# Layer 0's second feed-forward product in rows, first feed-forward products of high and low parts

## The chip, the core and the metric

The kernel runs on one core of a Trainium2 chip. The metric is the device time of one execution in microseconds (us). Five engines work in order, each through its own list of instructions, and wait for each other on semaphores: TensorE (PE in the profile, with its weight loads as PEld), VectorE (DVE), ScalarE (ACT), GpSimd (POOL) and SyncE (SP), which here only issues transfers. SBUF is the memory that all of them read; PSUM holds what TensorE writes, in eight banks of 128 x 512 float32.

## The reference, cut to what matters

A sequence of four layers on 128 batches of 64 tokens with 128 features, in float32.

```python
# layer 0 (x is the query, ctx gives keys and values; 16 heads of 8; mask j < i)
x = layer_norm(x + attention(x, ctx) @ Wo + bo, ln1_g, ln1_b)
x = layer_norm(x + relu(x @ W1 + b1) @ W2 + b2, ln2_g, ln2_b)
# layer 1 (16 heads of 8, no mask)
x = x + attention(x, ctx) @ Wo + bo
x = x + gelu(x @ W1 + b1) @ W2 + b2
# layer 2: gate and routing by an agreement of text and pooled context, then
out = (fused - mu) / sqrt(var + eps) * gamma + beta
# layer 3: RMS norm, attention over ctx (16 heads of 64), residual
```

W1 is 128 x 512 and W2 512 x 128 in both feed-forward blocks.

## The kernel before

The 128 batches go in 16 groups of 8 (512 tokens; "group" below). Within a group every layer is a set of steps: `q.0`, `S.0.0`, `h.0.3`, `lnF.2` and so on, with the layer or the norm as the first number. Activations lie mostly as columns (features on the partitions, 512 tokens along the free axis).

What sets the order is a table written out by hand, `PLANS` (lines 52 to 374): for each engine, tokens `step@number`. There are five tables: for group 0, group 1, the middle groups (2 to 13), group 14 and group 15. `program` (line 419) adds `TURN` times the group to each number and sorts; so the numbers are sort keys, and steps of up to three or four groups interleave. Each engine then runs its list through `step`, with the semaphore waits of the code. `BANKS` says for each of the tiles in `TILES` which PSUM bank it takes in each group; `occupants` and `freed` derive from that which earlier tile must be emptied first.

The steps that matter here, for one group:

- Layer 0, norms. `o.0` (attention output, as rows: tokens on the partitions), `attout.0` (VectorE adds `xb`, the query plus bo, into `z[0]`), `stats.0`, `rstd.0` (GpSimd, L1211 and L1214), `z.0` (L1401, in place), `lnF.0` (four transposes to columns, L784), `ln_out.0` (ScalarE, scale and shift by the columns ln1_g and ln1_b into `x1T[0]`, L1093).
- Layer 0, feed-forward. `h.0.j` is a product of 128 x 128 of W1 with `x1T[0]`, 512 columns, in float32; `relu.j` evicts it into `hT[0]`; `f.0.j` adds a 128 x 128 block of W2 times `hT[0][j]`, 512 columns, float32, to one bank. `ffn.0` adds b2 and the residual into `x1T[0]` (columns); `lnT.1` transposes it back to rows, and `stats.1`, `rstd.1`, `z.1` read that bank; `lnF.1` and `ln_out.1` follow.
- Layer 1, feed-forward. The same with `attout.1` (into `x2T`), `h.1.j`, `gelu`, `f.1.j`, `ffn.1`; no norm.
- Layer 2. `ag`, `amax`, `route`, `gate_pre`, `gate`, `vis_route`, `fuse`, then `lnT.2`, `stats.2`, `rstd.2`, `z.2`, `y_gamma`, `y_beta`, `lnF.2`, `yn`, `yn_high`, `yn_low`.
- Layer 3. `k3.p`, `v3.b`, `q3.p` (8 each) are already products of high and low parts: a float32 matrix is split into a high part (rounded to float32r) and the rest, and three float32r products (`split_mm`: high by high, high by low, low by high) add up in one bank. Then `S3`, `shift3`, `PT3`, `O3`, `out3`.

Where all matmuls go through one helper they have one line: L775 for products, L784 for transposes. `S`, `O`, `S3` and `O3` use quadrants of the array; there are four of each in a group.

`room0` is shared: its halves are `Qm` and `Km` of layer 0, and all of it is later `hT[0]`. Weights are split at the start: ScalarE makes high parts and GpSimd low parts of wv3 and wq3 (1024 columns each, L1187), VectorE those of the rest, from a staging area in `Q3`.

Of the kernel before, what the change touches and what calls it, by code (L numbers as in the profile page):

```python
# [40 lines left out]

SPLIT = {"Wk0": 0, "Wk1": 128, "wk3": 256, "wv3": 1280, "wq3": 2304}
SPLIT_COLS = 3328
# [16 lines left out]
            k3.0@47.7038 v3.5@47.8346 lnF.0@49.2666 h.0.0@49.6616 h.0.2@50.6300 h.0.1@51.3697 f.0.0@51.6349  # L60
            h.0.3@53.7060 f.0.1@55.7402 f.0.2@56.8570 f.0.3@56.9451 v3.2@57.3867 lnT.1@58.5411 lnF.1@63.4254
            q.1@65.2031 S.1.0@65.5433 shift.1.0.3@66.1208 shift.1.0.0@66.6723 k3.5@67.5333 shift.1.0.1@68.9726
            shift.1.0.2@70.9232 v3.6@72.7421 k3.1@77.7189 PT.1.0.3@77.9647 PT.1.0.0@78.1573 PT.1.0.1@79.5369
            PT.1.0.2@80.0380 S.1.1@81.2070 shift.1.1.1@82.3234 shift.1.1.3@83.2682 shift.1.1.0@83.4502
            shift.1.1.2@86.3345 O.1.0@87.0144 PT.1.1.1@87.1879 PT.1.1.0@87.3286 PT.1.1.3@87.3984 PT.1.1.2@87.8689
            O.1.1@88.3121 o.1@89.6424 h.1.3@90.1382 h.1.0@90.2882 h.1.1@92.1638 h.1.2@92.3455 f.1.0@97.2596
            f.1.1@98.0677 f.1.2@98.5410 f.1.3@101.2150 k3.4@105.3820 ag@110.3410 k3.7@113.5220 gp@114.1320
            v3.4@115.8820 k3.3@116.5880 v3.7@116.6470 v3.1@117.1190 v3.0@119.6770 v3.3@119.8970 lnT.2@123.3730
            lnF.2@125.7290 q3.3@127.5660 q3.6@129.1610 q3.4@130.6100 q3.5@131.0950 q3.1@131.5740 q3.2@133.3160
            q3.7@137.5670 q3.0@137.6160 rows@138.2340 S3.0@138.9690 shift3.0.0@139.6870 S3.1@139.9590  # L70
            shift3.0.1@140.5950 shift3.1.1@143.8110 shift3.1.0@144.1230 PT3.0.0@144.3720 PT3.0.1@146.2250
            S3.2@146.3050 O3.0@148.4840 PT3.1.0@148.8260 shift3.2.1@149.7340 PT3.1.1@152.7200 S3.3@153.3430
            shift3.2.0@153.6090 out3.0@154.6540 shift3.3.0@154.6870 O3.1@158.5370 shift3.3.1@159.2370 PT3.2.0@159.6410
            PT3.2.1@161.6710 O3.2@166.0900 out3.1@167.0310 out3.2@168.7080 PT3.3.0@170.6680 PT3.3.1@173.1100
# [1494 lines left out]
```

## Time and profile before

| | |
|---|---|
| median of 3 runs | 1482.91 us (1477.45 to 1483.3) |
| span of the profiled execution | 1479.9 us |
| TensorE busy (matmul) | 1400.7 us, 95% |
| VectorE busy | 1069.0 us, 72% |
| ScalarE busy | 961.1 us, 65% |
| GpSimd busy | 504.4 us, 34% |
| mean granted clock of TensorE | 0.988 of full |

The span goes from the first to the last instruction of one execution. Busy times are unions over an engine's instructions, so engines overlap each other; matmuls are pipelined, and the duration of one reaches into the next. Some matmul records can be missing from a trace.

### The profile page before, as it was taken

The page shows a single profiled execution, that of the slowest core. Times are in us where ns is not written, and L with a number is a line of the kernel's source. Part 1 is how long each engine was busy: PE and PEld are TensorE (multiplying, and loading weights), DVE is VectorE, ACT ScalarE, POOL GpSimd, SP SyncE. Part 2 cuts the span into 40 slices and gives each one's busy share as a digit, 9 for nine tenths or more (in the row PEclk, how much of TensorE's full clock was granted, in tenths as well). Part 3 has the DMA queues.
Part 4 walks back from the last instruction along what each step waited for, and adds up shares of the span by engine and source line. Part 5 has one row for each costly group of instructions (what it writes and reads, how often), then busy time and mean ns, then how long its engine had stood idle before and what let it go on. Part 6 is the DMA issues. An engine that isn't in the chain of part 4 may idle for free.

```text
span 1479.9 us, 48812 instructions
## 1 busy us (share of the span) xinstructions
PE 1400.7 (95%) x20359; PEld 1034.4 (70%) x20359; DVE 1069.0 (72%) x2647; ACT 961.1 (65%) x1879; POOL 504.4 (34%) x539
## 2 busy tenths in 40 slices
...
DMA packets 27798, 20.01 MB, mean 14 GB/s; under 512 B 1088, under 2 KB 27200, under 8 KB 27328
## 3 DMA queue, kind: packets, MB, share of 16 engines
...
q14 instruction: 48, 0.39, 0.1%
...
## 4 chain that ended last, share of the span: by engine, by line
PE 77%; DVE 12%; ACT 4%; POOL 4%; issue 3%; DMA 0%; SPq 0%; POOLq 0%; DVEq 0%; ACTq 0%
PE bank L775 63%; PE bank L784 13%; ACT prob L1154 2%; DVE sums L1490 1%; POOL rstd L1214 1%; DVE z L1401 1%; ACT probT L1086 1%; POOL prob L1227 1%; DVE stats L1386 1%; DVE half_ctx L1355 1%; DVE negmax L1484 1%; POOL prob L1207 1%; DVE negmax L1336 1%; DVE aT L1362 1%; DVE amax L1414 1%
## 5 line engine op out<-in xcount | busy, mean ns | idle before, releaser
L1207 POOL TENSOR_TENSOR prob<-prob,rinv 128x512 f32<-128x512 f32 x256 | 261.5, 1043 | 327.2 <-DVE rinv L1343 326.6
L784 PE MATMUL bank<-cst,prob 128*128 128x128 f32 x1536 | 208.6, 276 | 12.0 <-POOL prob L1227 6.1
L1227 POOL TENSOR_TENSOR prob<-prob,rinv 128x512 f32<-128x512 f32 x128 | 132.6, 1043 | 222.6 <-DVE rinv L1494 222.1
L784 PEld LDWEIGHTS bank<-cst,prob 128*128 128x128 f32 x1536 | 172.6, 141 | 47.9 <-issue 37.6
L1086 ACT ACTIVATE probT<-bank 128x512 f32<-128x512 f32 x256 | 140.1, 602 | 97.5 <-PE bank L784 94.9
L1079 ACT ACTIVATE prob<-bank 128x512 f32<-128x512 f32 x256 | 141.8, 603 | 73.7 <-PE bank L775 73.4
L1336 DVE TENSOR_REDUCE negmax<-bank 128x8 bf16<-128x512 f32 x256 | 161.3, 682 | 35.7 <-PE bank L775 35.7
L1341 DVE TENSOR_REDUCE sums<-prob 128x8 f32<-128x512 f32 x256 | 167.4, 654 | 19.7 <-ACT prob L1079 19.2
L775 PE MATMUL bank<-negmax,ident_b 128*128 128x512 bf16 x384 | 125.4, 389 | 8.0 <-DVE negmax L1336 4.2
L1154 ACT ACTIVATE prob<-bank,rms_rows 128x256 f32<-128x256 f32 x256 | 105.9, 481 | 37.3 <-PE bank L775 37.3
L775 PEld LDWEIGHTS bank<-wt,Q 128*128 128x128 f32 x1024 | 121.7, 192 | 7.9 <-issue 5.9
L775 PE MATMUL bank<-room,wt 128*128 128x512 f32 x256 | 123.4, 603 | 0.0
L775 PE MATMUL bank<-wt,Q 128*128 128x128 f32 x1024 | 122.9, 276 | 0.0
L1211 POOL TENSOR_TENSOR var_eps<-mv,ln_eps 128x4 f32<-128x4 f32 x48 | 14.6, 305 | 286.3 <-DVE mv L1391 286.3
L1484 DVE TENSOR_REDUCE negmax<-bank 128x8 bf16<-128x512 f32 x128 | 82.7, 660 | 27.3 <-PE bank L775 27.2
L1490 DVE TENSOR_REDUCE sums<-prob 128x8 f32<-128x512 f32 x128 | 85.5, 668 | 19.1 <-ACT prob L1154 18.6
L1167 ACT ACTIVATE Q<-bank 128x512 f32<-128x512 f32 x128 | 75.2, 605 | 37.1 <-PE bank L775 36.9
L1131 ACT ACTIVATE K<-bank 128x512 f32<-128x512 f32 x128 | 74.5, 613 | 35.1 <-PE bank L775 35.0
L1162 ACT ACTIVATE prob3T<-bank 128x512 f32<-128x512 f32 x128 | 76.8, 608 | 27.5 <-PE bank L784 26.7
L1136 ACT ACTIVATE V<-bank 128x512 f32<-128x512 f32 x128 | 71.6, 604 | 30.4 <-PE bank L775 30.2
L775 PE MATMUL bank<-room 32*128 32x128 f32 x2048 | 72.9, 280 | 15.7 <-ACT prob L1079 10.5
L1355 DVE TENSOR_SCALAR half_ctx<-bank,cst,vec 128x126 f32<-128x126 f32 (+1 forms) x128 | 46.2, 403 | 57.3 <-PE bank L775 57.2
...
## 6 DMA issues: line engine op xcount, KB each, us to landing
...
wt<-in_weights SPq DMA_DIRECT2D x4, 128.0 KB, 10.3
...
```

The costliest lines, as they stand in the source:

```text
L775: return nc.tensor.matmul(o, lhsT, rhs, start=start, stop=stop, skip_group_check=True)
L784: last = nc.tensor.transpose(o[:, k * P:(k + 1) * P], src(k), ident)
L1079: nc.scalar.activation(prob[l][:, t].rearrange("p c k -> p (c k)"), bank(g, "S", l, u, t)[:, :], ACT.Exp, scale=SCALE8).then_inc(exp_ready ...
L1086: nc.scalar.activation(probT[:, t].rearrange("p s q -> p (s q)"), bank(g, "PT", l, u, t)[:, :], ACT.Identity).then_inc(probT_ready.sem, 1)
L1154: last = nc.scalar.activation(prob3[:, m % 2, :, i, :].rearrange("p (t e) k -> p t e k", e=2)[:, :, e, :], bank(g, "S3", m, e)[:, 256 * i: ...
L1162: nc.scalar.activation(prob3T[:, 4 * h:4 * h + 4, :].rearrange("p j q -> p (j q)"), bank(g, "PT3", m, h)[:, :], ACT.Identity).then_inc(pro ...
L1207: nc.gpsimd.tensor_tensor(pr, pr, ri, ALU.mult).then_inc(norm_ready.sem, 1)
L1227: nc.gpsimd.tensor_tensor(pr, pr, ri, ALU.mult).then_inc(norm3_ready.sem, 1)
L1336: nc.vector.tensor_reduce(negmax[l][:, t, :], bank(g, "S", l, u, t)[:, :].rearrange("p (c k) -> p c k", c=8), AX.X, ALU.max, negate=True). ...
L1341: nc.vector.tensor_reduce(sums[l][:, t, :], prob[l][:, t], AX.X, ALU.add).then_inc(sum_ready.sem, 1)
L1484: nc.vector.tensor_reduce(negmax3[:, m % 2, e, :], bank(g, "S3", m, e)[:, :].rearrange("p (c k) -> p c k", c=8), AX.X, ALU.max, negate=Tru ...
L1490: nc.vector.tensor_reduce(sums3[:, m % 2, 4 * h:4 * h + 4].rearrange("p j i -> p (j i)"), prob3[:, m % 2, 4 * h:4 * h + 4].rearrange("p j ...
```

## The change

- First feed-forward products (`h.0.j`, `h.1.j`) become `split_mm`: W1 of both layers is split at the start (GpSimd does the low part), the input is split by two new steps for each layer: `xh` on ScalarE (high part of `x1T[0]` or `x2T` into `h_high`) and `xl` on GpSimd (the rest into `h_low`). One pair of buffers serves both layers, so `xh` waits for the last `h` of the other layer.
- Layer 0's second product gives rows: `hT[0]` blocks of 128 tokens are the weights and W2 is the moving operand, 16 products of 128 columns. `ffn.0` adds the bank to `z[0]`, and `stats.1` and `z.1` read `z[0]`; `lnT.1` and its bank are gone. The residual in rows is made by a new step `res` on GpSimd: `z[0]` times ln1_g, plus ln1_b + b2_0, from constants in rows that are made at the start (two more columns to rows in `text_weights`).
- The tables of orders and banks are new. `TURN` is 85.718 instead of 89.4057.
- Small constants share tiles, gamma and beta take the place of Wv0 and Wv1 (the load waits for `low_v`), and a few waits are stated anew (`km.0`, the first `S3` of a group, `rms_rows`).

```diff
-for _n, _w in [("W1_0", 512), ("W2_0", 512), ("W1_1", 512), ("W2_1", 512), ("wo3", 1024)]:
+for _n, _w in [("W2_0", 512), ("W2_1", 512), ("wo3", 1024)]:
     WCOL[_n] = _at
     _at += _w
 WCOLS = _at
 
-SPLIT = {"Wk0": 0, "Wk1": 128, "wk3": 256, "wv3": 1280, "wq3": 2304}
-SPLIT_COLS = 3328
+SPLIT = {"Wk0": 0, "Wk1": 128, "wk3": 256, "wv3": 1280, "wq3": 2304, "W1_0": 3328, "W1_1": 3840}
+SPLIT_COLS = 4352
...
-TURN = 89.4057
+TURN = 85.718
...
+LEADER = {}
+for _kind, _index, _group in PROGRAM["PE"]:
+    LEADER.setdefault((_kind, _group), _index)
...
+        w_text, w_gate, gamma, beta = w("WtT"), w("WgtT"), w("Wv0"), w("Wv1")
...
+        h_high = sb("h_high", [P, TOK], F32R)
+        h_low = sb("h_low", [P, TOK], F32R)
...
-                    pe.wait_ge(*(ffn_ready(g, 0) if n == 1 else fused_ready(g)))
-                    src = x1T[0] if n == 1 else x2T
-                    transpose4(bank(g, "lnT", n), lambda k: src[:, k * P:(k + 1) * P]).then_inc(lnT_filled.sem, 1)
+                    pe.wait_ge(*fused_ready(g))
+                    transpose4(bank(g, "lnT", n), lambda k: x2T[:, k * P:(k + 1) * P]).then_inc(lnT_filled.sem, 1)
                 elif kind == "lnF":
                     n, = index
                     pe.wait_ge(*z_ready(g, n))
@@ -916,18 +901,27 @@
                 elif kind == "h":
                     l, j = index
                     if g == 0:
-                        pe.wait_ge(rest_loaded, REST)
-                    pe.wait_ge(*(ln_out(g, 0) if l == 0 else attout_ready(g, 1)))
-                    mm(bank(g, "h", l, j)[:, :], w(f"W1_{l}", j * P), (x1T[0] if l == 0 else x2T)[:, :])\
+                        pe.wait_ge(low_w1, 1)
+                    pe.wait_ge(*h_low_ready(g, l))
+                    split_mm(bank(g, "h", l, j)[:, :], w_split(f"W1_{l}", j * P), (h_high[:, :], h_low[:, :]))\
                         .then_inc(h_filled.sem, 1)
                 elif kind == "f":
                     l, j = index
+                    if g == 0:
+                        pe.wait_ge(rest_loaded, REST)
                     if j == 0:
                         for empty in freed(g, "f", l):
                             pe.wait_ge(*empty)
                     pe.wait_ge(*(relu_ready(g, j) if l == 0 else gelu_ready(g, part=j)))
-                    mm(bank(g, "f", l)[:, :], w(f"W2_{l}", j * P), hT[l][:, j, :], start=(j == 0), stop=(j == FT - 1))\
-                        .then_inc(ffn_step.sem, 1)
+                    if l == 0:
+
+                        for k in range(CH):
+                            last = mm(bank(g, "f", 0)[:, k * P:(k + 1) * P], hT[0][:, j, k * P:(k + 1) * P], w("W2_0", j * P),
+                                      start=(j == 0 and k == 0), stop=(j == FT - 1))
+                        last.then_inc(ffn_step.sem, 1)
+                    else:
+                        mm(bank(g, "f", 1)[:, :], w("W2_1", j * P), hT[1][:, j, :], start=(j == 0), stop=(j == FT - 1))\
+                            .then_inc(ffn_step.sem, 1)
...
-                    if m == 0:
+                    if (m,) == LEADER["S3", g]:
...
-                mm(text_bank[:, 3 * P:4 * P], bo_columns, ident, start=False).then_inc(text_filled, 1)
+                for i, columns in enumerate((bo_columns, g1_columns, b1_columns)):
+                    last = mm(rows_bank[:, i * P:(i + 1) * P], columns, ident, start=(i == 0))
+                last.then_inc(text_filled, 1)
...
+                elif kind == "xh":
+
+                    l, = index
+                    if l == 0:
+                        act.wait_ge(*ln_out(g, 0))
+                        if g:
+                            act.wait_ge(*last_h(g - 1, 1))
+                    else:
+                        act.wait_ge(*attout_ready(g, 1))
+                        act.wait_ge(*last_h(g, 0))
+                    nc.scalar.activation(h_high[:, :], (x1T[0], x2T)[l][:, :], ACT.Identity).then_inc(h_high_ready.sem, 1)
...
+            def last_h(g, l):
+                return max((h_filled(g, l, j) for j in range(FT)), key=lambda filled: filled[1])
...
+                        low_part("W1_0", high_w1, low_w1)
...
+                elif kind == "xl":
+                    l, = index
+                    pool.wait_ge(*h_high_ready(g, l))
+                    nc.gpsimd.tensor_tensor(h_low[:, :], (x1T[0], x2T)[l][:, :], h_high[:, :], ALU.subtract)\
+                        .then_inc(h_low_ready.sem, 1)
+                elif kind == "res":
+                    pool.wait_ge(*lnF_filled(g, 0))
+                    nc.gpsimd.tensor_tensor(z[0][:, :, :], z[0][:, :, :], g1_rows[:, :].unsqueeze(1).broadcast_to([P, CH, P]),
+                                            ALU.mult).then_inc(scaled_ready.sem, 1)
+                    pool.wait_ge(*scaled_ready(g))
+                    nc.gpsimd.tensor_tensor(z[0][:, :, :], z[0][:, :, :], b1_rows[:, :].unsqueeze(1).broadcast_to([P, CH, P]),
+                                            ALU.add).then_inc(residual_ready.sem, 1)
...
+                    if g and l == 0:
+                        dve.wait_ge(*ffn_step(g - 1, 0, FT - 1))
...
-                    src, dst = ((x1T[0], x1T[0]), (x2T, x1T[1]))[l]
-                    nc.vector.scalar_tensor_tensor(dst[:, :], bank(g, "f", l)[:, :], v(f"b2_{l}"), src[:, :], ALU.add, ALU.add)\
-                        .then_inc(ffn_ready.sem, 1)
+                    if l == 0:
+                        dve.wait_ge(*residual_ready(g))
+                        nc.vector.tensor_tensor(z[0][:, :, :], bank(g, "f", 0)[:, :].rearrange("p (c f) -> p c f", c=CH),
+                                                z[0][:, :, :], ALU.add).then_inc(ffn_ready.sem, 1)
+                    else:
+                        nc.vector.scalar_tensor_tensor(x1T[1][:, :], bank(g, "f", 1)[:, :], v("b2_1"), x2T[:, :],
+                                                       ALU.add, ALU.add).then_inc(ffn_ready.sem, 1)
                 elif kind == "stats":
                     n, = index
                     l = n // 2
-                    dve.wait_ge(*(lnT_filled(g, n) if n else attout_ready(g, 0)))
-                    rows = bank(g, "lnT", n)[:, :].rearrange("p (c f) -> p c f", c=CH) if n else z[0]
+                    dve.wait_ge(*(attout_ready(g, 0), ffn_ready(g, 0), lnT_filled(g, 2) if n == 2 else None)[n])
+                    rows = bank(g, "lnT", 2)[:, :].rearrange("p (c f) -> p c f", c=CH) if n == 2 else z[0]
...
-                        dve.wait_ge(*exp3_ready(g - 1, DUOS - 1, 1))
+                        dve.wait_ge(*exp3_ready.whole(g - 1))
```

By `BANKS`, the four tiles of `S.1.0` in a middle group follow in their banks, before: both tiles of `S3.0`, `k.1` and one tile of `S.0.0`; after: the first tile of `S3.0`, `k.1`, `q.1` and the first tile of `S.0.0`.

Of the orders, this is a part of a middle group's turn as the sorting gives it; the number in brackets is the group, counted from the one whose `lnT.2` it is.

```
TensorE before: ... ag(+1) O.0.1(+2) k3.5(+1) gp(+1) v3.3(+1) k3.0(+1) o.0(+2) v3.4 v3.7 k3.7 v3.5 k3.4 v3.1 k3.6(+1)
  lnT.2(+1) v3.0(+1) lnF.0(+2) gv(+2) cT(+3) xT(+3) h.0.* (+2) lnF.2(+1) f.0.*(+2) q3.3(+1) q.0(+3) k.0(+3) lnT.1(+2) ...
  ... S3.0(0) k.1(+1) shift.0.0.3(+2) shift3.0.0(0) shift.0.0.2(+2) shift.0.0.1(+2) shift3.0.1(0) S3.1(0) S.1.0(+1) ...
  ... O3.3(0) o.1(+1) PT.0.0.2(+2) v.0(+2) h.1.*(+1) ...
TensorE after: ... ag(+1) O.0.1(+2) gp(+1) q.0(+3) o.0(+2) k3.0 v3.5 k3.4 v3.4 k3.7 v3.1 k3.6 v3.2 k3.3 v3.6(+1) cT(+3)
  lnF.0(+2) lnT.2(+1) v3.3 v3.7 k3.5 v3.0(+1) h.0.*(+2) lnF.2(+1) f.0.0(+2) gv(+2) f.0.1 f.0.2 f.0.3(+2) k.0(+3) q3.2 ...
  ... S3.0(0) shift.0.0.0(+2) k.1(+1) shift3.0.0(0) S3.1(0) shift3.0.1(0) shift.0.0.2(+2) shift3.1.0(0) S.1.0(+1) ...
  ... o.1(+1) v.1(+2) PT.0.0.0(+2) S.0.1(+2) PT.0.0.2(+2) h.1.0 h.1.1(+1) ...
GpSimd after: ... norm.0.0.0(+2) xl.1(+1) norm.0.1.*(+2) rstd.0(+2) xl.0(+2) rstd.2(+1) xb(+3) res(+2) rstd.1(+2) rms(+1) ...
ScalarE after: ... route gate(+1) K3.0 K3.4 K3.7 V3.4 K3.6 V3.2 V3.1 K3.3 V3.5(+1) ln_out.0(+2) xh.0(+2) V3.6 V3.7 V3.0 V3.3(+1) relu ...
VectorE before: ... z.2 y_gamma yn(+1) gv(+2) xT(+3) yn_low y_beta(+1) ...
VectorE after: ... z.2 y_gamma yn y_beta yn_low(+1) c_low(+3) gv(+2) ffn.0(+2) stats.1(+2) km.0(+3) z.1(+2) ...
TensorE, group 0, after: xT cT q.0 k.0 v.0 k3.2 S.0.0 ...; before: xT cT q.0 k.0 vis v.0 v.1 S.0.0 ...
```

## Rows read from the trace of the kernel before

**Rows 1.** The page, part 1: busy time, share of the span, instructions.
```profile
PE 1400.7 (95%) x20359; PEld 1034.4 (70%) x20359; DVE 1069.0 (72%) x2647; ACT 961.1 (65%) x1879; POOL 504.4 (34%) x539
```
**Rows 2.** Busy time by stretch: PE, PEld, DVE, ACT, POOL; granted clock, DMA share, GB/s.
```profile
382.30:1083.50 701.20, 687.05 (x10184) 510.65 (x10181) 528.78 (x1304) 477.73 (x936) 250.33 (x264) 1.00 0.04 11
0.00:100.00 100.00, 68.17 (x671) 45.32 (x672) 59.90 (x163) 38.99 (x67) 30.48 (x37) 0.90 0.20 60
1345.80:1479.90 134.10, 116.43 (x1748) 89.00 (x1748) 72.47 (x181) 77.76 (x162) 32.26 (x36) 0.96 0.02 6
```
**Rows 3.** Line of `amax`, 380 to 1090: ns min/median/max, first and last start us.
```profile
L1414 DVE TENSOR_REDUCE amax<-bank x9: 690/692/692, 382.3 to 1083.5; 128x8 f32<-128x512 f32 x9
```
**Rows 4.** Waits of TensorE, 382.3 to 1083.5: us in total, times, longest.
```profile
PE bank L775 <- ACT prob L1079: 6.5, 8, 1.1
...
PE bank L784 <- DVE z L1401: 1.3, 6, 0.5
```
**Rows 5.** Groups of matmuls by shape, 382.3 to 1083.5: busy us, mean ns | idle.
```profile
L784 PE MATMUL bank<-cst,prob 128*128 128x128 f32 x768 | 102.6, 275 | 2.1 <-POOL prob L1227 2.1
L775 PE MATMUL bank<-room,wt 128*128 128x512 f32 x128 | 61.5, 604 | 0.0
```
**Rows 6.** Timeline of TensorE in one turn: start us, us, what, count (f.0, q3, out3, transposes, v.1, S.0.1).
```profile
661.97 3.60 PE L775 MATMUL bank<-room,wt 128*128 128x512 f32 x8
...
668.79 0.40 PE L775 MATMUL bank<-yn_high,w_high 128*128 128x512 f32 x1
...
671.31 0.40 PE L775 MATMUL bank<-yn_high,w_low 128*128 128x512 f32 x1
...
702.45 3.73 PE L775 MATMUL bank<-wt,Q 128*128 128x128 f32 x32
706.01 3.22 PE L784 MATMUL bank<-cst,prob 128*128 128x128 f32 x28
...
710.25 0.39 PE L775 MATMUL bank<-wv_high,c_high 128*128 128x256 f32 x1
...
711.07 0.60 PE L784 MATMUL bank<-cst,prob 128*128 128x128 f32 x4
...
720.60 0.40 PE L775 MATMUL bank<-causal_rows,causal_pick 32*128 32x256 bf16 x8
...
721.82 1.13 PE L775 MATMUL bank<-room,wt 128*128 128x512 f32 x2
```
**Rows 7.** Groups by shape, ScalarE, then GpSimd, 382.3 to 1083.5.
```profile
L1093 ACT ACTIVATE x1T<-bank,vec 128x512 f32<-128x512 f32 x8 | 6.2, 780 | 3.8 <-PE bank L784 3.8
L1118 ACT ACTIVATE yn_high<-ynT 128x512 fp32r<-128x512 f32 x8 | 5.0, 630 | 4.8 <-DVE ynT L1462 4.8
...
L1197 POOL TENSOR_TENSOR xb<-x_in,bo_rows 128x512 f32<-128x512 f32 x8 | 10.3, 1286 | 0.0
```
**Rows 8.** Single lines of the whole span: duration ns min/median/max, first and last start.
```profile
L1214 POOL TENSOR_TENSOR rstd<-var_eps,half x48: 1006/1007/1472, 45.6 to 1433.6; 128x4 f32<-128x4 f32 x48
L1401 DVE TENSOR_SCALAR z<-z,mv,rstd x64: 334/343/1281, 46.7 to 1355.6; 128x128 f32<-128x128 f32 x64
L1409 DVE TENSOR_TENSOR room<-x1T,gv x16: 680/683/1452, 111.6 to 1421.9; 128x512 f32<-128x512 f32 x16
```
**Rows 9.** Timelines around `lnF.2` of one turn: GpSimd, VectorE, TensorE.
```profile
657.84 1.01 POOL L1214 TENSOR_TENSOR rstd<-var_eps,half 128x4 f32<-128x4 f32 x1
...
658.95 1.36 DVE L1401 TENSOR_SCALAR z<-bank,mv,rstd 128x128 f32<-128x128 f32 x4 [1.47 <-POOL rstd L1214]
...
663.68 0.69 DVE L1466 TENSOR_TENSOR yn_low<-ynT,yn_high 128x512 fp32r<-128x512 f32 x1
...
661.53 0.60 PE L784 MATMUL bank<-cst,z 128*128 128x128 f32 x4
```
**Rows 10.** GpSimd at the start: the group of low parts, then the timeline.
```profile
L1187 POOL TENSOR_TENSOR w_low<-Q,w_high 128x1024 fp32r<-128x1024 f32 x2 | 4.7, 2373 | 3.2 <-ACT w_high L1075 3.2
...
24.31 4.04 POOL L1207 TENSOR_TENSOR prob<-prob,rinv 128x512 f32<-128x512 f32 x4 [1.03 <-DVE rinv L1343]
```

More of the change, by code:

```diff
@@ L60 @@
[L60 to L74, printed above, removed]
@@ new lines @@
+        "DVE": """
+            xT@-16.589 c_low@-7.941 km.0@1.946 vm.0@2.573 max.0.0.0@9.228 max.0.0.3@13.363 max.0.0.1@13.365
+            max.0.0.2@14.165 sum.0.0.0@15.437 sum.0.0.1@15.922 sum.0.0.2@18.141 max.0.1.0@18.579 max.0.1.2@18.580
+            sum.0.0.3@22.964 max.0.1.1@22.965 max.0.1.3@27.375 sum.0.1.2@28.673 sum.0.1.0@28.674 vis@29.824
+            sum.0.1.3@30.726 sum.0.1.1@31.585 vm.1@31.586 ctx.0.0@33.938 ctx.0.1@38.221 attout.0@38.222
+            stats.0@39.438 z.0@45.406 ffn.0@45.408 stats.1@48.180 gv@49.788 z.1@49.960 km.1@55.710 max.1.0.0@66.194
+            max.1.0.1@67.774 max.1.0.3@67.775 max.1.0.2@68.702 sum.1.0.1@69.573 sum.1.0.3@70.469 sum.1.0.0@70.925
+            max.1.1.1@73.164 sum.1.0.2@73.165 max.1.1.0@74.062 max.1.1.3@74.299 max.1.1.2@79.272 sum.1.1.1@79.273
+            sum.1.1.0@79.274 sum.1.1.2@79.743 sum.1.1.3@81.227 ctx.1.0@85.227 ctx.1.1@86.913 attout.1@88.290
+            ffn.1@94.944 agree@94.945 amax@104.297 gate_pre@109.543 vis_route@109.746 fuse@109.930 stats.2@110.320
+            z.2@111.081 y_gamma@111.618 yn@114.083 yn_low@114.084 y_beta@114.908 rms_own@122.412 max3.0.0@123.311
+            rms_rows@123.927 max3.0.1@124.113 max3.1.0@124.461 max3.1.1@126.463 sum3.0.0@129.581 sum3.0.1@131.068
+            max3.2.0@133.815 sum3.1.0@135.417 sum3.1.1@135.418 max3.2.1@135.561 max3.3.0@135.678 max3.3.1@135.679
+            sum3.3.1@146.579 sum3.2.0@151.885 sum3.2.1@152.763 sum3.3.0@158.881 out@195.260""",
```

605 lines of the change are left out of this document (295 added, 310 removed).

## The prediction

> **What bounds the kernel now.** I read the page first: TensorE is busy 95% of the span of 1479.9 us [rows 1]. An average hides stages, so the stretches come next [rows 2]: in the first 100 us TensorE works 68.2 us at a mean granted clock of 0.90, in the last 134.1 us it works 116.4, and from 382.3 to 1083.5 it is busy 98% of the time at the full clock. The one maximum per group, `amax`, gives the rhythm: 9 of them lie in that stretch, first and last at its ends, so a group costs 701.2 / 8 = 87.65 us [rows 3]. I call that a turn. The waits of TensorE in those 8 turns [rows 4] name what is idle: of 14.15 us (701.20 - 687.05), or 1.77 a turn, 6.5 us is a matmul of layer 1's scores held by the exponentials (0.81 a turn) and 1.3 us a transpose held by `z` (0.16). So the time is the sum of TensorE's work; another engine counts only where TensorE waits for it.
>
> **What TensorE's work changes by.** The busy time of one matmul overlaps its neighbour's, so I take the pitch: a run's length [rows 6] less one matmul's own time [rows 5], over the steps between. A float32 product of 512 columns is two instructions of (3.60 - 0.60) / 7 = 0.429 us, so 0.857. A product of high and low parts is three instructions; from 668.79 to 671.31 are 11 steps of 0.229, so 0.687. Float32 of 128 columns: (3.73 - 0.28) / 31 = 0.111 an instruction. A transpose: (3.22 - 0.28) / 27 = 0.109.
> First products: 8 a turn, 8 x (0.857 - 0.687) = 1.36 us less. `lnT.1` goes: 4 x 0.109 = 0.44 less. Layer 0's second product goes from 4 x 0.857 = 3.43 to 32 x 0.111 = 3.55 (16 products of two instructions): 0.12 more; the run that gives this pitch is out3, which changes its weights as often, so the loads are in it. Sum 1.68 us a turn, over 16 groups 26.9. A switch between whole-array and quadrant work may cost TensorE something too, but the turn keeps its 16 quadrant steps and has one adjacent pair of them instead of two: nothing, with 0.3 a turn as the bound, a quarter of the 1.22 us that `S.0.1` takes in all [rows 6].
>
> **What the other engines take on.** ScalarE gets two `xh` a turn, like `yn_high`, 0.63 us each [rows 7]; it is busy 477.7 / 8 = 59.7 us of a turn [rows 2], so 61. GpSimd gets two `xl` (half of a 1024-wide low part, 2.37 / 2 = 1.19 [rows 10]) and two passes of `res` (as `xb`, 1.29 [rows 7]): 5.0 us on 31.3 [rows 2]. Both stay far below a turn. VectorE's `ffn.0` changes operands, `z.1` and `stats.1` read SBUF: nothing. What counts are the two new hand-offs:
> - `h.0`. From the end of `lnF.0` on TensorE come 0.17 us until the last transpose is out (0.28 - 0.11), `ln_out` 0.78 [rows 7], `xh` 0.63, `xl` 1.19, and four crossings of 0.10 (the gap from `rstd`'s end to `z` [rows 9]): 3.2 us. In front of `h.0` TensorE now has `lnT.2` (0.44) and four products of layer 3 (2.75): 3.2. I take 0.1 us of wait a turn, bounds 0 to 0.6 (one eviction, timed as `xh`, ahead of `ln_out`).
> - `h.1`. `attout` (as `ln_out`), `xh`, `xl` and the same passages: 3.2 us. The cover is `v.1` (0.82), two tiles of transposes (0.87) and `S.0.1` (1.22) [rows 6]: 2.9. I take 0.3, bounds 0 to 0.6.
> Queued behind the waiting `xl.0` on GpSimd are `rstd.2`, `xb`, `res`; behind `xl.1` four norms of the next group; behind `xh` on ScalarE four evictions, or a `probT` and gelu. The input of `rstd.2` is there about when `xl.0` ends. `res` ends some 4 us after `rstd.2` (three operations of 1.29), while TensorE still has half the `h` and the second products (3.55), so `ffn.0` does not wait for it. `km.0` follows `ffn.0` on VectorE anyway, so its new wait is free, as are those for the last `h`, in `rms_rows` and of the first S3, all long past.
>
> **What the orders and banks do.** The numbers behind the @ are sort keys: the old table spaces groups by 89.41 where the trace has 87.65, so the new 85.72 is no time either. I read from the order only who follows whom. `S.1.0` reused a bank of `S3.0` whose last matmul stood two steps earlier; in the new table the holders of its banks are five or more steps back, so I take the 0.81 us as gone. `lnF.0` gets 7.3 us of other work behind `o.0` (ten products and `cT`) instead of 5.9 (eight and `lnT.2`), so its 0.16 goes too: 0.97 a turn, for 15 turns 14.6 us (bounds 0, and all 1.77, which is 26.6). The new waits take 0.4 x 15 = 6.0 (bounds 0 and 22, at 1.5 a turn, both hand-offs and the switches at their ends).
>
> **Head and end.** Group 0 is a chain, not a sum. GpSimd now makes a third low part of 2.37 us ahead of the first norm, before which it was idle for 1.03 [rows 10]: 1.3 late. Two more row constants ahead of `q.0` and `k3.2` ahead of `S.0.0` (0.69) add about as much, and the load of split weights is a third larger. I take 3 us, bounds 0 to 6. At the end `lnT.2` of the last group gets more cover, while `xh` and `xl` lengthen its chain: nothing, 3 either way.
>
> **Sum.** 1479.9 - 26.9 - 14.6 + 6.0 + 3.0 = 1447.4 us of span. The span lies 3.0 below the median of the three runs, 1482.91, so the median becomes 1450 us, 2.2% less. In the trace a turn would last 87.65 - 1.68 - 0.97 + 0.4 = 85.4.
>
> **Rivals.**
> 1. Rows in which VectorE and GpSimd hold each other. `rstd` takes 1.01 us, but 1.47 at most; `z` from SBUF 0.34, once 1.28; `agree` 0.68, once 1.45 [rows 8]. After `z.2` VectorE goes on to `y_gamma` and ends with `yn_low`, while GpSimd has done its `rstd` and stands idle [rows 9]; the change moves `y_beta` in between and gives GpSimd `xb` and both `res` there. If each of these three operations of VectorE (0.69 as `yn_low`) is held for one of 1.29, layer 3's queries come 3.9 us later. From the start of `lnF.2` to the end of `yn_low` it is 2.8 us today [rows 9], and TensorE will have `lnF.2`, the second products and `k.0` in front of them, 0.44 + 3.55 + 0.69 = 4.7; so 1.9 are covered, and 2.0 a turn would show, 0.7 where two are held. At 1.3 between these, 15 x 1.3 = 20 us come back: 1470.
> The Trainium skill has the reason in "SBUF — State Buffer", section "Who interferes with whom": VectorE and GpSimd share a pair of SBUF ports as an exclusive lock, and an operation of VectorE with two SBUF inputs blocks fully against one of GpSimd that reads SBUF. By that rule low parts and `res` on GpSimd speak against this change; the trace agrees, with 1.01 against 1.47 us.
> 2. The low part comes late, and the kernel gets slower. ScalarE must evict nine tiles between the gate and `ln_out.0`. If it is four behind (4 x 0.63 = 2.5 us) where `h.0` wants its input, and `xh.1` stands as far behind the exponentials, TensorE waits 5.0 a turn instead of 0.4: 1450 + 15 x 4.6 = 1519. From 1.5 us at each `h` on ((1.68 + 0.97 + 0.4) / 2) the gain is gone. Against it: ScalarE waited 3.8 / 8 = 0.5 us a turn for `lnF.0` [rows 7], so it is not behind today.
> 3. The order frees all waits and the hand-offs hide: 1479.9 - 26.9 - 26.6 + 3 + 3.0 = 1432.
> 4. The new order has other waits of the old size and the hand-offs cost 1.5 a turn: 1479.9 - 26.9 + 22 + 3 + 3.0 = 1481, no change.
>
> **Chances.** Forecast (1440 to 1462) 0.50; rival 3 (below 1440) 0.20; rival 1 (1462 to 1475) 0.18; rival 4 0.08; rival 2 0.04. A difference under 0.5% (1475.5 to 1490.3) is about what a measurement of this kernel cannot tell from no change. So faster 0.88, same 0.08, slower 0.04. The range leaves out rivals 2 and 4 and the lowest part of rival 3, and takes in the bounds of the head and of the single waits: 1428 to 1473.
>
> **What would show it.** A turn between `amax` and `amax` of 85.4 us; 24 matmuls at 0.229 in place of 16 at 0.429 for the first products; no score matmul that waits for an exponential; waits of TensorE for GpSimd's low part of a few tenths. Rival 1 shows as `y_gamma`, `y_beta`, `yn_low`, `res` or `xb` well above 0.69 and 1.29 us with layer 3's queries waiting for `yn_low`; rival 2 as waits for the low part above a microsecond. I am wrong if a turn is above 86.5 or below 84.3, or if the first 100 us hold clearly less of TensorE's work.

## The result, and the profile after

The changed kernel takes 1437.2 us (median of 4 runs, 1435.3 to 1440.8), the kernel before 1481.3 in the same job (4 runs, 1477.5 to 1483.3). The ratio is 0.971, with a 95% interval of 0.969 to 0.973: 2.9% less time. The forecast was 1450, its range 1428 to 1473.

The page's busy line and the stretches answer to [rows 1, 2]; columns as there.

```profile
PE 1371.4 (96%) x20811; PEld 1083.2 (76%) x20811; DVE 1080.1 (75%) x2651; ACT 981.3 (68%) x1912; POOL 591.7 (41%) x604
```
```profile
358.50:1046.50 688.00, 676.74 (x10419) 537.53 (x10414) 538.77 (x1306) 488.00 (x952) 294.52 (x296) 1.00 0.04 11
...
0.00:100.00 100.00, 73.43 (x769) 53.69 (x770) 66.00 (x180) 49.41 (x83) 39.66 (x44) 0.93 0.20 60
1308.30:1433.70 125.40, 111.47 (x1715) 87.77 (x1713) 70.03 (x178) 79.88 (x165) 36.83 (x40) 1.00 0.02 6
```

The line of `amax`, to set beside [rows 3]:

```profile
L1447 DVE TENSOR_REDUCE amax<-bank x9: 673/673/675, 358.5 to 1046.5; 128x8 f32<-128x512 f32 x9
```

TensorE is busy 29.3 us less (1400.7 - 1371.4) and idle 16.9 us less (79.2 to 62.3). Not all of the 29.3 is work: the new products and the missing transposes make 16 x 1.41 = 22.6 by their pitches (the table of the section on the prediction). Most of the rest can be TensorE's granted clock, which the prediction did not price. It was 0.988 of full on average before and is 0.995 now: 0.90 and 0.93 in the first 100 us, 0.96 and 1.00 in the last stretch. Short of the full clock were (1 - 0.988) x 1479.9 = 17.8 us before and (1 - 0.995) x 1433.7 = 7.2 now. As an estimate from these rows, up to 10.6 us of the gain are clock.

A turn now takes 688.0 / 8 = 86.00 us, against 87.65. Where the 46.2 us of span (1479.9 - 1433.7) went is read from the starts of the fourth and the twelfth `amax`. I call "head" the start of the fourth less three turns. It falls from 382.3 - 3 x 87.65 = 119.3 us to 358.5 - 3 x 86.00 = 100.5, by 18.8. Eleven turns to the twelfth give 18.2. What follows the twelfth is 9.2 shorter, 6.6 of that if four more turns gain as much (up to the sixteenth `amax` it is 4.2, behind it 5.0). Of the head's 18.8 only 7.9 are there at the first `amax` (114.3 to 106.4 us); the other 10.9 arise in the three intervals up to the fourth. So the turns brought about what the new TensorE work explains, and the first groups brought nearly 19 us where I had put a loss of 3.

The waits of TensorE in those 8 turns, as in [rows 4]: us in total, times, longest.

```profile
PE bank L761 <- DVE negmax L1517: 4.2, 8, 0.5
PE bank L761 <- ACT probT L1082: 1.8, 8, 0.2
...
PE bank L761 <- DVE aT L1391: 1.6, 8, 0.2
```

The scores' wait for an exponential and the transposes' wait for `z` are gone, and with them 0.26 us a turn of transposes that waited for `prob` (L1227 before). In their place stand one of `shift3` for a negated maximum (0.53 a turn) and one of `o.0` for the attention output (0.20). No wait for the low part is listed. The timelines say more. First the hand-off to `h.0` in one turn, ScalarE, GpSimd, then TensorE:

```profile
628.33 0.78 ACT L1089 ACTIVATE x1T<-bank,vec 128x512 f32<-128x512 f32 x1 [0.21 <-PE bank L770]
629.14 0.63 ACT L1101 ACTIVATE h_high<-x1T 128x512 fp32r<-128x512 f32 x1
629.85 1.29 POOL L1230 TENSOR_TENSOR h_low<-x1T,h_high 128x512 fp32r<-128x512 f32 x1 [3.78 <-ACT h_high L1101]
```
```profile
631.11 0.40 PE L761 MATMUL bank<-w_high,c_low 128*128 128x512 f32 x1
631.34 0.42 PE L761 MATMUL bank<-h_high,w_high 128*128 128x512 f32 x1
...
633.93 0.39 PE L761 MATMUL bank<-h_high,w_low 128*128 128x512 f32 x1
...
635.86 2.92 PE L761 MATMUL bank<-wt,room 128*128 128x128 f32 x24
...
655.90 0.60 PE L770 MATMUL bank<-cst,prob 128*128 128x128 f32 x4
656.34 0.38 PE L761 MATMUL bank<-negmax,ident_b 128*128 128x512 bf16 x1
...
688.15 0.66 PE L770 MATMUL bank<-cst,prob 128*128 128x128 f32 x4
688.79 0.47 PE L761 MATMUL bank<-h_high,w_high 128*128 128x512 f32 x1
```

`h.0` starts one pitch (0.23 us) behind the matmul ahead of it: no wait, though the low part ended at 631.14, just 0.20 earlier. So it is in all 8 turns (0.19 to 0.22). `h.1` is another matter. Four transposes normally hold TensorE for 0.44 us from start to start (655.90 to 656.34); the four ahead of `h.1` hold it for 0.64 (688.15 to 688.79). The end of the last one is modelled, reaches into the wait and hides it: `h.1` waits about 0.2 us in every turn, 0.14 to 0.15 us behind the low part's end, and the list of waits does not have it.

The pitches: `h.0` is 12 matmuls, 11 steps from 631.34 to 633.93, 0.235 each; rows of the second product (2.92 - 0.28) / 23 = 0.115 each.

Last, the two engines that share a port, the groups of VectorE by shape in those 8 turns (busy us, mean ns | idle):

```profile
L1485 DVE TENSOR_TENSOR y<-z,wt 128x512 f32<-128x512 f32 x8 | 11.9, 1482 | 0.8
...
L1489 DVE TENSOR_TENSOR y<-y,wt 128x512 f32<-128x512 f32 x8 | 8.3, 1036 | 0.0
...
L1499 DVE TENSOR_TENSOR yn_low<-ynT,yn_high 128x512 fp32r<-128x512 f32 x8 | 5.4, 679 | 0.0
```

`y_gamma` is held in every turn (1.48 us), `y_beta` for a part (1.04), `yn_low` not (0.68 as before): rival 1's mechanism is there. But in the turn of the timelines above `yn_low` ends at 637.74 and layer 3's queries start at 639.33, behind other work of TensorE. `lnF.2`, `yn_low` and the first query product:

```profile
634.17 0.60 PE L770 MATMUL bank<-cst,z 128*128 128x128 f32 x4
...
637.06 0.68 DVE L1499 TENSOR_TENSOR yn_low<-ynT,yn_high 128x512 fp32r<-128x512 f32 x1
...
639.33 0.39 PE L761 MATMUL bank<-yn_high,w_high 128*128 128x512 f32 x1
```

### The profile page after: what moved, and what is told of

It is laid out like the page before. It is cut to its first block, busy times and chain, and to the rows that moved or that the text cites. A ratio compares the mean times of both kernels' runs of the same rounds, so it can differ in the third digit from the quotient of the medians.

```text
span 1433.7 us, 49869 instructions
## 1 busy us (share of the span) xinstructions
PE 1371.4 (96%) x20811; PEld 1083.2 (76%) x20811; DVE 1080.1 (75%) x2651; ACT 981.3 (68%) x1912; POOL 591.7 (41%) x604
## 4 chain that ended last, share of the span: by engine, by line
PE 76%; DVE 12%; ACT 5%; issue 4%; POOL 2%; DMA 0%; SPq 0%; ACTq 0%; DVEq 0%; POOLq 0%
PE bank L761 64%; PE bank L770 12%; ACT probT L1082 2%; DVE negmax L1517 2%; DVE room L1347 1%; DVE sums L1370 1%; DVE half_ctx L1384 1%; ACT L1113 1%; ACT prob L1075 1%; DVE aT L1391 1%; DVE negmax L1365 1%; DVE x1T L1411 0%; POOL w_low L1197 0%; DVE amax L1447 0%; DVE y L1531 0%
## 5 line engine op out<-in xcount | busy, mean ns | idle before, releaser
L770 PE MATMUL bank<-cst,prob 128*128 128x128 f32 x1536 | 215.1, 276 | 3.4 <-POOL prob L1218 1.9
L1075 ACT ACTIVATE prob<-bank 128x512 f32<-128x512 f32 x256 | 144.9, 600 | 46.0 <-PE bank L761 45.7
L761 PE MATMUL bank<-negmax,ident_b 128*128 128x512 bf16 x384 | 134.5, 385 | 10.7 <-DVE negmax L1517 6.9
L1174 ACT ACTIVATE Q<-bank 128x512 f32<-128x512 f32 x128 | 71.8, 599 | 37.0 <-PE bank L761 36.7
L1153 ACT ACTIVATE Q<-bank 128x512 f32<-128x512 f32 x128 | 69.7, 603 | 24.6 <-PE bank L761 24.3
L761 PEld LDWEIGHTS bank<-prob3T,V 64*64 64x64 f32 x4096 | 67.5, 134 | 23.2 <-issue 21.4
L761 PE MATMUL bank<-prob3T,V 64*64 64x64 f32 x4096 | 76.1, 221 | 7.1 <-issue 3.7
L1169 ACT ACTIVATE prob3T<-bank 128x512 f32<-128x512 f32 x128 | 73.5, 605 | 10.5 <-PE bank L770 10.4
## 6 DMA issues: line engine op xcount, KB each, us to landing
Q<-in_split_weights SPq DMA_DIRECT2D x1, 2048.0 KB, 10.6
```

Of the source, the lines that this page charges most:

```text
L761: return nc.tensor.matmul(o, lhsT, rhs, start=start, stop=stop, skip_group_check=True)
L770: last = nc.tensor.transpose(o[:, k * P:(k + 1) * P], src(k), ident)
L1075: nc.scalar.activation(prob[l][:, t].rearrange("p c k -> p (c k)"), bank(g, "S", l, u, t)[:, :], ACT.Exp, scale=SCALE8).then_inc(exp_ready ...
```

## The experiments

Theory A: the time is TensorE's work plus its waits. The products give what their pitches say. The new order's worth is that it covers the hand-offs, and it re-arranges the first groups. Against it: (B) the products' gain went elsewhere and the new order alone made the difference, or the reverse, the products would have gained in any order; (C) VectorE and GpSimd holding each other still costs time; (D) the hand-offs have cover to spare, as the list of waits says. Ratios are to the kernel before, each from the runs of its own job; turn and head as above, from one profile each. no_res and the changed kernel, equal in time, have turns of 86.35 and 86.00, so less than 0.4 says nothing there; the heads of the four fastest kernels scatter from 98.5 to 101.8, so less than 3 says nothing there.

| kernel | ratio (95%) | median us | turn | head |
|---|---|---|---|---|
| before | 1 | 1481.3 | 87.65 | 119.3 |
| changed kernel | 0.971 (0.969 to 0.973) | 1437.2 | 86.00 | 100.5 |
| h_one_product | 0.984 (0.981 to 0.987) | 1460.6 | 87.68 | 102.6 |
| f_in_columns | 1.004 (1.001 to 1.007) | 1488.4 | 88.84 | 107.4 |
| f_in_columns_2 | 0.998 (0.997 to 1.000) | 1480.3 | 88.57 | 102.9 |
| order_only | 1.021 (1.018 to 1.024) | 1514.3 | 90.43 | 109.5 |
| order_only_2 | 1.009 (1.006 to 1.011) | 1495.1 | 89.52 | 107.1 |
| old_order | 1.042 (1.039 to 1.046) | 1544.9 | 90.96 | 126.8 |
| no_res | 0.972 (0.970 to 0.973) | 1438.5 | 86.35 | 98.5 |
| xl_twice | 1.001 (1.000 to 1.003) | 1481.5 | 88.94 | 102.9 |
| s10_first | 0.973 (0.971 to 0.975) | 1441.0 | 86.21 | 100.7 |
| xl1_on_vector | 0.973 (0.970 to 0.975) | 1441.4 | 86.51 | 101.8 |

**The products back, one at a time.**

```diff
-split_mm(bank(g, "h", l, j)[:, :], w_split(f"W1_{l}", j * P), (h_high[:, :], h_low[:, :]))\
+mm(bank(g, "h", l, j)[:, :], w_split(f"W1_{l}", j * P)[0].bitcast(F32), (x1T[0], x2T)[l][:, :])\
```

> The changed kernel, but the first feed-forward products are single float32 products again; high and low parts of their input are still made, and each product still waits for the low part. W1's low part is left out of the product. If the time follows TensorE's work, 8 products a turn cost 0.857 instead of 0.70 us: +1.3 a turn, +20 us over 16 groups, so 1457 us and a turn of 87.3. If the new products' gain had gone into other waits, it would stay within 4 us of 1437. The first 350 us tell of the head: if the new order made its gain, TensorE's idle time up to the fourth maximum stays near 31 us; if the products did, it goes to 42.

Measured 1460.6, 23 us above the changed kernel, and a turn of 87.68 (+1.68, where 1.3 was expected, within what the turns can tell). The products' gain is real and reaches the time. The head rises by 2.1 only, and TensorE's idle time up to the fourth `amax` is 30.2 us (31.2 in the changed kernel, 42.3 before), so the first products did not make the head's gain.

```diff
-last = mm(bank(g, "f", 0)[:, k * P:(k + 1) * P], hT[0][:, j, k * P:(k + 1) * P], w("W2_0", j * P),
+mm(bank(g, "f", l)[:, :], w(f"W2_{l}", j * P), hT[l][:, j, :], start=(j == 0), stop=(j == FT - 1))
...
+pe.wait_ge(*(ffn_ready(g, 0) if n == 1 else fused_ready(g)))
+src = x1T[0] if n == 1 else x2T
...
+nc.vector.scalar_tensor_tensor(dst[:, :], bank(g, "f", l)[:, :], v(f"b2_{l}"), src[:, :], ALU.add, ALU.add)
```

> The changed kernel with layer 0's second product in columns again: four products of 512 columns, the transposes of lnT.1 back in front of lnF.1 (in a bank of their own), no step res on GpSimd. TensorE's work alone: +0.44 for the transposes, -0.24 for the products (3.67 to 3.43), so +0.2 a turn and +3 us: 1440. The chain from the last product to lnF.1 grows by the transposes and two crossings, some 0.9 us; behind a cover that was laid out without it this shows as 0.5 to 1.5 a turn: 1448 to 1463 in all, and a first maximum 1 to 3 us later than 106.4. If rows only save the transposes, it stays at 1440.

A miss: 1488.4, 51 us above. The largest wait of TensorE in the 8 turns, and its place in one of them:

```profile
PE bank L783 <- ACT Q L1169: 17.1, 8, 2.1
```
```profile
669.60 1.37 DVE L1446 TENSOR_SCALAR z<-bank,mv,rstd 128x128 f32<-128x128 f32 x4
671.01 0.12 PEld L783 LDWEIGHTS bank<-causal_rows,causal_pick 32*128 32x128 bf16 x8 [2.57 <-DVE z L1446]
671.02 0.40 PE L783 MATMUL bank<-causal_rows,causal_pick 32*128 32x256 bf16 x8 [2.13 <-ACT Q L1169]
```

The scores `S.0.0` of the next group stood until `z.1` (669.60 to 670.97) had read the bank that I had given to `lnT.1`; the row of the weights names `z`, the row of the matmul an eviction. So I gave it another place:

```diff
-lnT.1@31.8000
+lnT.1@30.6195
...
-S.0.0@-51.296
+S.0.0@-51.2945
```

> As f_in_columns, with a better place for lnT.1: it comes two steps behind the last product of the second layer (there it was four), and the scores S.0.0 of the next group go behind lnF.1, so that they don't wait for lnT.1's bank. In f_in_columns TensorE stood 2.13 us a turn in front of S.0.0 until z.1 was done. If the place and the bank made that wait, what is left is the transposes and the longer chain, 0.2 to 0.5 of work and 0.3 to 0.9 of wait a turn: 1446 to 1459. If columns cost a turn 2 us by the chain itself, it stays at 1475 or above.

1480.3, 43 us above the changed kernel: the second half of the expectation, columns cost by the chain itself. The waits of the 8 turns:

```profile
PE bank L792 <- DVE z L1446: 6.7, 8, 0.8
PE bank L792 <- ACT K L1154: 5.5, 8, 0.7
```

Both are transposes (L792): `lnF.1` waits 0.84 for `z.1`, `lnT.1` itself 0.69 in front. Rows are therefore worth much more than the transposes that they save: they take one step out of the chain from the last product to `lnF.1`, and 1.5 us of waits a turn with it. Of the 2.57 us a turn (88.57 - 86.00) these waits are 1.5 and TensorE's work 0.2; the other 0.9 has no name in the trace. A better order for columns than mine may exist; it wasn't tried.

**Orders and products crossed.**

Here the changed kernel gets the old tables without `lnT.1`; `xh.0` stands right behind `ln_out.0`, `xh.1` behind the last `probT` of layer 1, `xl.0` behind `rstd.0`, and `xl.1` behind those norms of the next group that TensorE needs before `o.1`.

```diff
-TURN = 85.718
+TURN = 89.4057
```

> The old tables of orders and banks with both new products; the new steps of ScalarE and GpSimd stand right behind those that they wait for. h.0 follows lnF.0 at once there, so TensorE should wait for the high part, the low part and two crossings, 0.63 + 1.29 + 0.2 = 2.1 us a turn at h.0, and 0 to 2 at h.1, against 1.68 less work: between 1481 + 15 x 0.4 = 1487 and 1481 + 15 x 2.4 = 1517. If the hand-offs hide in any order, TensorE's work alone counts: 1481 - 27 = 1454.

1544.9, slower than the upper end. The waits of 8 turns, and the two hand-offs on TensorE:

```profile
PE bank L847 <- ACT probT L1168: 16.3, 16, 1.8
PE bank L847 <- POOL h_low L1316: 13.6, 8, 1.7
```
```profile
687.06 0.47 PE L847 MATMUL bank<-h_high,w_high 128*128 128x512 f32 x1 [1.69 <-POOL h_low L1316]
...
745.18 0.47 PE L847 MATMUL bank<-h_high,w_high 128*128 128x512 f32 x1 [1.80 <-ACT probT L1168]
```

1.7 us at `h.0` (expected 2.1) and 1.8 at `h.1` (expected 0 to 2; the low part ended at 745.03, 0.15 earlier, as in every turn, so the name `probT` is the wrong one). That was the forecast part. Two things were not in it: the head is 7.5 us later than before, and a turn is 3.3 longer where waits of 3.5 less 1.4 of work would make 2.1. Most of that rest of 1.2 is TensorE's clock. It was full (1.00) all through these 8 turns before and in the changed kernel; here it was not, as a stretch and four matmuls of `h.1` show, behind a wait of 1.80 us that ended at 653.62:

```profile
655.00:660.00 5.00, 5.00 (x26) 4.35 (x25) 0.00 (x0) 3.05 (x5) 0.72 (x1) 0.69 0.35 105
```
```profile
653.93 0.39 PE L847 MATMUL bank<-h_low,w_high 128*128 128x512 f32 x1
654.16 0.39 PE L847 MATMUL bank<-h_high,w_low 128*128 128x512 f32 x1
...
656.26 0.63 PE L847 MATMUL bank<-h_high,w_low 128*128 128x512 f32 x1
656.69 0.63 PE L847 MATMUL bank<-h_high,w_high 128*128 128x512 f32 x1
```

The pitch goes from 0.23 to 0.43 us: the clock has fallen from 2.4 to 1.2 GHz, for some 3.4 us. This came behind 5 of the 16 hand-off waits of the 8 turns (four at `h.1`, one at `h.0`). Half of 3.4 us is lost each time, so 5 x 1.7 / 8 = 1.06 us a turn, an estimate from these rows.

```diff
-pe.wait_ge(*h_low_ready(g, l))
-split_mm(bank(g, "h", l, j)[:, :], w_split(f"W1_{l}", j * P), (h_high[:, :], h_low[:, :]))\
+pe.wait_ge(*(ln_out(g, 0) if l == 0 else attout_ready(g, 1)))
+mm(bank(g, "h", l, j)[:, :], w_split(f"W1_{l}", j * P)[0].bitcast(F32), (x1T[0], x2T)[l][:, :])\
...
-pe.wait_ge(*fused_ready(g))
+pe.wait_ge(*(ffn_ready(g, 0) if n == 1 else fused_ready(g)))
```

> The new tables of orders and banks with the old products: first products in float32 straight from the norm's output and attout (W1's low part left out, no high and low parts of the input), second product in columns with lnT.1. If the order itself is worth about 0.4 us a turn and 14 us in the first groups, as the two traces suggest, this lies at 1481 - 6 - 14 = 1461, with TensorE idle about 31 us up to the fourth maximum. If the order is only there to hide the hand-offs, it stays at 1481, with 42 us idle there.

> As order_only (new tables, old products, W1's low part left out), with lnT.1 and S.0.0 placed as in f_in_columns_2. Single float32 products cost 23 us in h_one_product (1460.6 against 1437.2), so this should lie 23 us above f_in_columns_2, at 1469 to 1482. If the new order is worth something by itself, it is below 1470; if its worth is only to carry the new products, it lies between 1475 and 1490, as the kernel before.

Both runs also leave out the steps `xh`, `xl` and `res`. They take 1514.3, and 1495.1 with the better place: above the kernel before, and above every expectation. By themselves the new tables lose, with `lnT.1` where I put it. The four corners:

| ratio, turn, head | old products | new products |
|---|---|---|
| old tables | 1, 87.65, 119.3 | 1.042, 90.96, 126.8 |
| new tables | 1.009, 89.52, 107.1 (order_only_2) | 0.971, 86.00, 100.5 |

Neither half of the change gains alone, each with one placing by hand of the steps that it adds; together they take 2.9%. So both forms of B fall for the turn. In old_order the clock has a part in it: at 0.977 on average, 0.023 x 1542.9 = 35.5 us were short of full, 17.7 more than before, of 63.0 us more span.

For the head the tables do most: 12.2 us with the old products, 26.3 with the new ones. TensorE's idle time in the head (up to the fourth `amax`, less that of three turns) is 37.0 us before and 44.2 in old_order, and 24.9 to 28.3 with the new tables, whatever the products (h_one_product, the changed kernel, f_in_columns_2, order_only_2). The clock does some of the rest. Up to the fourth `amax`, (1 - granted clock) x length, summed over stretches of 5 us, is 11.9 us before, 17.1 in old_order, 11.9 in order_only_2 and 6.9 in the changed kernel. As estimates, up to 5.2 of old_order's 7.5 us are clock, none of order_only_2's 12.2, and up to 5.0 of the changed kernel's 18.8.

The first 100 us of old_order and of order_only_2, to set beside [rows 2]:

```profile
0.00:100.00 100.00, 65.89 (x690) 48.42 (x691) 58.21 (x165) 39.92 (x67) 36.58 (x41) 0.90 0.19 60
```
```profile
0.00:100.00 100.00, 73.70 (x724) 49.90 (x725) 64.62 (x176) 44.17 (x74) 33.84 (x39) 0.88 0.19 60
```

TensorE is busy 65.9 us there in the old order and 73.7 in the new one: other work fills the gaps of group 0's chain (the clock, 0.90 and 0.88, makes at most 2 of these 7.8 us). Which of the moved steps does it was not tried.

**The hand-offs' cover, and the shared port.**

```diff
 nc.gpsimd.tensor_tensor(h_low[:, :], (x1T[0], x2T)[l][:, :], h_high[:, :], ALU.subtract)\
+    .then_inc(h_low_first.sem, 1)
+pool.wait_ge(*h_low_first(g, l))
+nc.gpsimd.tensor_tensor(h_low[:, :], (x1T[0], x2T)[l][:, :], h_high[:, :], ALU.subtract)\
```

> The changed kernel with each low part of the input made twice on GpSimd, the same values both times: the hand-off to h.0 and to h.1 is 1.3 to 1.4 us longer. By the starts of the records h.0 follows the low part's end by 0.19 us and h.1 by 0.15 us in every turn, though the page shows no wait there: if that means no slack, TensorE waits 1.2 to 1.4 more at each, 2.4 to 2.8 a turn, 36 to 42 us: 1473 to 1479. If the page's reading holds (no wait, cover to spare at both), it stays under 1442. If only h.1 is without slack, half: 1457.

1481.5: 44 us, all of the change's gain, for 1.3 us on each hand-off, a little above the 1473 to 1479 expected of no slack at either. D falls. The waits, and `h.0` in one turn:

```profile
PE bank L762 <- POOL h_low L1234: 10.7, 8, 1.3
PE bank L762 <- ACT V L1144: 8.9, 8, 1.1
```
```profile
652.77 1.27 POOL L1234 TENSOR_TENSOR h_low<-x1T,h_high 128x512 fp32r<-128x512 f32 x1
```
```profile
652.68 0.40 PE L762 MATMUL bank<-w_high,c_low 128*128 128x512 f32 x1
654.19 0.47 PE L762 MATMUL bank<-h_high,w_high 128*128 128x512 f32 x1 [1.11 <-ACT V L1144]
```

`h.0` starts 0.15 us behind the second low part; the list calls that wait one for an eviction of V3. In the changed kernel it started 0.20 behind, so its slack is 0.05; `h.1` starts 0.15 behind and has none.

```diff
-                        dve.wait_ge(*residual_ready(g))
...
-res@40.421
```

> The changed kernel without the step res on GpSimd; the residual then goes into layer 0's second norm without its scale and shift, which are left out. In the changed kernel y_gamma takes 1.48 us, y_beta 1.04 and agree 1.47, where VectorE's and GpSimd's operations overlap. If they hold each other but TensorE has work in front of it all (layer 3's queries begin 1.6 us after their low part is there), y_gamma falls to about 0.7 and the time stays at 1437, 2 us either way. If the hold costs time, as rival 1 of the prediction has it, 0.7 to 2.0 us a turn come back: 1407 to 1427.

1438.5, no difference, while `y_gamma` and `y_beta` fall to what they were before:

```profile
L1463 DVE TENSOR_TENSOR room<-x1T,gv 128x512 f32<-128x512 f32 x8 | 11.8, 1474 | 0.3
...
L1506 DVE TENSOR_TENSOR y<-z,wt 128x512 f32<-128x512 f32 x8 | 5.5, 693 | 0.8
...
L1510 DVE TENSOR_TENSOR y<-y,wt 128x512 f32<-128x512 f32 x8 | 5.5, 682 | 0.0
```

So `res` is what holds them, 0.79 and 0.35 us a turn, and none of it reaches the time: C falls for `res`. `agree` (`room` from `x1T` and `gv`) is held too, 0.68 us before and 1.47 in the changed kernel, beside the norms of GpSimd, and no_res leaves that as it is. What this hold costs was not tried; no wait of TensorE bears its name.

**Two attempts at more.**

```diff
-S.1.0@43.335
+S.1.0@43.035
```

> The changed kernel with one step of TensorE's order moved for groups 3 to 13: the scores S.1.0 of the next group go ahead of shift3.1.0, which waits 0.52 us a turn for VectorE's negated maximum. If S.1.0 has its inputs by then, its 1.2 us cover that wait: 11 x 0.5 = 5.7 us less, 1431.5. If its keys or its four banks are not there yet, the wait only changes its name: 1437.

1441.0, no gain: the second half of the expectation. The wait of `shift3` for its negated maximum (L1603 here) is off the list. `S.1.0` itself now stands 0.23 us without a named cause, and its own first shift 0.28 for another negated maximum, that of `S.1.0`:

```profile
PE bank L847 <- issue: 5.2, 12, 1.0
PE bank L847 <- DVE negmax L1451: 2.2, 9, 0.3
```
```profile
654.38 1.17 PE L847 MATMUL bank<-room 32*128 32x128 f32 x32 [0.23 <-issue]
...
657.46 0.39 PE L847 MATMUL bank<-negmax,ident_b 128*128 128x512 bf16 x1 [0.28 <-DVE negmax L1451]
```

Together they are 0.51, where `shift3` waited 0.52.

```diff
+elif kind == "xd":
+    dve.wait_ge(*h_high_ready(g, 1))
+    nc.vector.tensor_tensor(h_low[:, :], x2T[:, :], h_high[:, :], ALU.subtract)
```

> The changed kernel with layer 1's low part of the input made by VectorE, right behind attout.1, instead of GpSimd: 0.68 instead of 1.27 us. In the changed kernel h.1 starts 0.15 us behind the low part's end in every turn, and the four transposes ahead of it last 0.64 us from start to start where others take 0.44: a wait of 0.2 us a turn that the records hide. If that is right, 0.2 x 15 = 3 us go: 1434. If VectorE, held until the high part is there, delays what is queued behind it, it stays at 1437 or above.

1441.4, no gain, but the hidden wait shows. The transposes ahead of `h.1` and `h.1` in one turn, and a wait that is new:

```profile
694.50 0.66 PE L793 MATMUL bank<-cst,prob 128*128 128x128 f32 x4
694.92 0.48 PE L784 MATMUL bank<-h_high,w_high 128*128 128x512 f32 x1
```
```profile
PE bank L784 <- DVE negmax L1388: 1.8, 8, 0.2
```

From 0.64 to 0.42 us: the 0.2 a turn were there and are gone. VectorE stood 0.7 us in front of its new step, the maxima behind it came later, and the shift of `S.0.1` now waits those 0.2. Neither attempt beats the changed kernel.

## Why the prediction came out as it did

The time lies in the range, 12.8 us under the value forecast and below the likeliest case (1440 to 1462), in the interval of rival 3, but not for rival 3's reason: 1.41 us of a turn are still idle. Two steps missed, with opposite signs.

| a turn, us | forecast | measured |
|---|---|---|
| first products | -1.36 | 8 x (3 x 0.235 - 0.857) = -1.22 |
| `lnT.1` | -0.44 | -0.44 |
| second product in rows | +0.12 | 32 x 0.115 - 3.43 = +0.25 |
| old waits (`S.1.0`, `lnF.0`) | -0.97 | -0.97 |
| wait of `h.0`, `h.1` | +0.1, +0.3 | 0, +0.2 |
| waits elsewhere (what is left) | 0 | +0.53 |
| sum | -2.25 | -1.65 |

- **TensorE's work.** The method (pitch times count) holds. The pitches were a little short: 0.235 instead of 0.229 for a float32r matmul, 0.115 instead of 0.111 for a row instruction. h_one_product puts the first products at 1.68 a turn and 23 us in all.
- **`lnT.1` as 0.44 us.** Right as work, wrong as its whole price: f_in_columns_2 shows 2.57 us a turn for columns in this order, 1.5 of them waits of the longer chain and 0.9 without a name. The prediction counted none of that, and so took the order's gain in waits for the order's alone.
- **The hand-offs.** 3.2 us against 3.2 of cover at `h.0` and 2.9 at `h.1` gave waits of 0.1 and 0.3; 0 and 0.2 were measured, and xl_twice shows that no slack is left. From 1.5 us at each the gain should be gone (rival 2's point): with 1.3 more at each it is.
- **"I take the 0.81 us as gone."** It went, but the step stopped there: `shift3` (0.53, where nothing of that size stood before) and `o.0` (0.20) wait now. With the wait for `prob` (0.26) gone as well, about half a microsecond a turn came back, rival 4 by half. That is most of the way from a turn of 85.4 to 86.0.
- **Head and end: the step that failed.** "I take 3 us, bounds 0 to 6" added up what the change puts into group 0's chain and left out what the new tables put into that chain's gaps. The additions do cost time where the order is old (head +7.5, up to 5.2 of it clock); with the new tables the head is 18.8 us earlier, 10.0 of it idle time and up to 5.0 clock. The order of groups 0 and 1 stood in the diff, and [rows 2] showed 31.8 of the first 100 us idle at a clock of 0.90: that was the place to count what could be moved there, though the gain was not all made in these 100 us.
- **Rival 1.** Its mechanism was there and its cover argument decided against it: it put 4.7 us of work in front of the queries, 5.2 were there in the turn shown (634.17 to 639.33), and by no_res all of the hold of `y_gamma` and `y_beta` was hidden. The Trainium skill's rule in "SBUF — State Buffer", section "Who interferes with whom", says that a VectorE instruction with two SBUF inputs contends with a GpSimd instruction that reads SBUF, and that one with at most one, outside the modes that use two ports, doesn't. The rows agree in the main: `y_gamma` and `y_beta` were held, while of the 128 steps `z` that read SBUF as their one tensor nearly half ran beside a longer operation of GpSimd and one of those was held (1.31 us, the others near 0.34).

The forecast sum missed by 13.7 us of span: the turns were to give 35.5 and gave 15 x 1.65 = 24.8; head and end were to cost 3 and gave 18.8 + 2.6 = 21.4. That the time still lies in the range is luck in part: a miss of 10.7 us in the turns was made up for by one of 24.4, the other way, in head and end.
